# Linear attention folded into one matrix per core, and a feed-forward part divided between two sparse products

### Which function is being tuned?

```python
xn = _layernorm(x)
# graph part: three sparse products, each of the result of the last
Tx_1 = spmm(x);  out = x @ weight[0] + Tx_1 @ weight[1]
for k in (2, 3):
    Tx_2 = 2.0 * spmm(Tx_1) - Tx_0
    out = out + Tx_2 @ weight[k]
    Tx_0, Tx_1 = Tx_1, Tx_2
# attention part: 8 heads of 32 columns
Q = elu(x @ Wq) + 1.0;  K = elu(x @ Wk) + 1.0;  v = (x @ Wv) / L
KV  = einsum('nshd,nshv->nhdv', K, v)
Z   = 1.0 / (einsum('nlhd,nhd->nlh', Q, K.sum(axis=1)) + ATT_EPS)
msg = einsum('nlhd,nhdv,nlh->nlhv', Q, KV, Z) * L
msg = layernorm(msg.reshape(N, L, C) @ Wm, g1, b1)
h   = relu(concat([x, msg]) @ W1) @ W2        # the feed-forward part
msg = x + layernorm(h, g2, b2)
```

### Which lines change?

In product 0 the block-diagonal key-value sums `kv_bd` are transposed and multiplied by `Wm` once, before the first turn, giving `kv_m`. `k_sum` repeats the summed keys over the 32 columns of a head, so that the matmul for the denominators gives them in turned form (columns by nodes), as a 128x256 block. VectorE takes the reciprocal of the block and multiplies the turned queries by it, and one pair of matmuls with `kv_m` gives the message. The two transposes of each turn, ScalarE's copy of them and the matmul with `Wm` on them are gone.

In product 1 only even turns do a feed-forward tile (tile t, 25 of them). The odd tiles' feed-forward part moves to even turns of product 2 (tile t+1, 24 of them). Their layer norm is computed there per tile, by nine small VectorE steps and a square root on ScalarE (`measure_h2`), and their result stays in SBUF; even tiles still pass through DRAM. Some buffers are single in place of double. Product 2 loads `W1` and `W2` too.

```diff
@@ the tail of the turns, in pairs @@
+def halves(eng, turn):
+    for t in range(2):
+        turn(t, t, 0)
+    with eng.Fori(1, NT // 2 - 1) as it:
+        turn(it * 2, 0, it)
+        turn(it * 2 + 1, 1, it)
+    for t in range(NT - 3, NT):
+        turn(t, t % 2, t // 2)
@@ TensorE, product 0 @@
-                        ins = pe.matmul(bank[1][:, m * (P + HH):(m + 1) * (P + HH)], t_q[:, m * P:(m + 1) * P], kv_bd[:, m, :],
-                                        start=True, stop=True)
-                    ins.then_inc(S["att"], 1)
-                    dense(t, h, 7, 14)
-                    pe.wait_ge(S["msg"], t * 2 + 2)
-                    wait_past(pe, S["mtc"], t)
-                    turned(bank[2], t_row).then_inc(S["mt"], 1)
-                    dense(t, h, 14, KD)
-                    pe.wait_ge(S["mtc"], t + 1)
+                        ins = pe.matmul(bank[1][:, m * P:(m + 1) * P], k_sum[:, m, :], t_q[:, 0, m * P:(m + 1) * P], start=True, stop=True)
+                    ins.then_inc(S["den"], 1)
+                    dense(t, h, 7, KD)
+                    pe.wait_ge(S["qz"], t + 1)
                     wait_past(pe, S["kept"], t)
-                    times(bank[3][:, 0:C], lambda c: t_mt[:, c, :], lambda c: wm[:, c, :], CK).then_inc(S["m"], 1)
+                    times(bank[3][:, 0:C], lambda c: t_q[:, 1, c * P:(c + 1) * P], lambda c: kv_m[:, c, :], CK).then_inc(S["m"], 1)
                     gathered(t, h)
@@ TensorE, products 1 and 2 @@
+                def fed_dense(t, h, i):
+                    if h or isinstance(t, int) and t + k > NT:
+                        dense(t, h, 0, KD)
+                        return
+                    pe.wait_ge(S["norm"], i + 1)
...
+                    times(bank[2][:, 0:C], lambda c: t_hid[:, c, :], lambda c: w2[:, c, :], FK).then_inc(S["o"], 1)
                     dense(t, h, 14, KD)
+
+                def turn1(t, h, i):
+                    fed_dense(t, h, i)
                     gathered(t, h)
...
-                def turn2(t, h):
-
-                    dense(t, h, 0, KD)
+                def turn2(t, h, i):
+                    fed_dense(t, h, i)
                     if past(t, 1):
                         turn_x(t - 1)
                     gathered(t, h)
                     if past(t, 1):
                         gate(t - 1)
@@ TensorE, ahead of product 0's turns @@
+                if k == 0:
+                    for m in range(CK):
+                        ins = pe.transpose(bank[2][:, m * P:(m + 1) * P], kv_bd[:, m, 0:P], ident[:, :])
+                    ins.then_inc(S["folded"], 1)
+                    pe.wait_ge(S["w_in"], 32)
+                    pe.wait_ge(S["folded"], 2)
+                    for m in range(CK):
+                        ins = pe.matmul(bank[2][:, m * C:(m + 1) * C], kv_t[:, m, :], wm[:, m, :], start=True, stop=True)
+                    ins.then_inc(S["folded"], 1)
+                    pe.wait_ge(S["folded"], 4)
+                pe.wait_ge(S["w_in"] if k != 1 else S["l3_in"], 64 if k else 32)
+                if k == 2:
+                    pe.wait_ge(S["l3_in"], 64)
+                halves(pe, (turn0, turn1, turn2)[k])
@@ VectorE, product 0 @@
+                    dve.wait_ge(S["den"], t + 1)
+                    dve.tensor_scalar(t_den[:, 0, :], bank[1][:, 0:C], ATT_EPS, None, ALU.add).then_inc(S["z"], 1)
                     dve.wait_ge(S["z"], t * 2 + 1)
                     dve.reciprocal(t_den[:, 1, :], t_den[:, 0, :]).then_inc(S["z"], 1)
                     dve.wait_ge(S["z"], t * 2 + 2)
...
+                    wait_past(dve, S["m"], t)
+                    dve.tensor_tensor(t_q[:, 1, :], t_q[:, 0, :], t_den[:, 1, :], ALU.mult).then_inc(S["qz"], 1)
@@ VectorE, product 2: statistics of one odd tile @@
+                def measure_h2(t, i):
...
+                    dve.wait_ge(S["kept"], i + 1)
+                    step(dve.bn_stats(st[:, :], t_h2[:, 1, :]))
+                    step(dve.tensor_tensor(m, st[:, 1:2], st[:, 4:5], ALU.add))
...
+                    dve.sem_inc(S["h2_var"], 1)
+                    dve.wait_ge(S["h2_root"], i + 1)
+                    dve.sem_inc(S["h2_end"], 1)
+                    step(dve.reciprocal(r, q))
@@ SyncE @@
+                if k:
...
+                    sp.dma_start(w1[:, :, :], kpc(v["w1"])).then_inc(S["l3_in"], 16)
+                    sp.dma_start(w2[:, :, :], kpc(v["w2"])).then_inc(S["l3_in"], 16)
```

More of the change, by code:

```diff
@@ L1060, in product_block @@
         if k < 2:
+            extra = sb("extra", [P, C])
             u_row = sb("u_row", [P, 2, C])
-            t_col = sb("t_col", [P, 2, CK, P])
-            t_row = sb("t_row", [P, C])
-            t_mt = sb("t_mt", [P, CK, P])
             t_out = sb("t_out", [P, 2, C])
+        t_col = sb("t_col", [P, 2 if k == 0 else 1, CK, P])
+        t_row = sb("t_row", [P, C])
+        t_mt = sb("t_mt", [P, CK, P])
         if k == 0:
             wq, wm = sb("wq", [P, CK, C]), sb("wm", [P, CK, C])
-            t_exp, t_q, t_den = sb("t_exp", [P, C]), sb("t_q", [P, C]), sb("t_den", [P, 2, HEADS])
-        if k == 1:
+            t_exp, t_q, t_den = sb("t_exp", [P, C]), sb("t_q", [P, 2, C]), sb("t_den", [P, 2, C])
+            kv_t, kv_m, k_sum = sb("kv_t", [P, CK, P]), sb("kv_m", [P, CK, C]), sb("k_sum", [P, CK, P])
+        if k:
             w1, w2 = sb("w1", [P, 2 * CK, F2]), sb("w2", [P, FK, C])
             g1c, b1c = sb("g1c", [P, CK]), sb("b1c", [P, CK])
-            m_in = sb("m_in", [P, 2, C])
+            m_in = sb("m_in", [P, C])
             t_hid = sb("t_hid", [P, FK, P])
@@ L1075, in product_block @@
             t_h2 = sb("t_h2", [P, 2, C])
-            t_n = sb("t_n", [P, 2, C])
+            t_n = sb("t_n", [P, C])
             gain = sb("gain", [P, C])
-            bias = sb("bias", [P, 2, C])
+            bias = sb("bias", [P, C])
             wgate = sb("wgate", [P, CK, NE])
@@ L1081, in product_block @@
             x_col = sb("x_col", [P, CK, P])
+            h2_stat = sb("h2_stat", [P, 6])
+            h2_mean, h2_var, h2_rstd = sb("h2_mean", [P, NT]), var, sb("h2_rstd", [P, NT])
+            extra = flat(x_col)
         S = {n: sem(n) for n in ("w_in u_by_act u_by_dve first_out0 first_out1 u_out0 u_out1 p0 p1 p2 p3 adj0 adj1 gathered0 gathered1 hot_made dense chunked "
@@ L1086, in product_block @@
         if k == 0:
-            S.update({n: sem(n) for n in "q qmin qexp qdone att z msg mt mtc m".split()})
-        if k == 1:
-            S.update({n: sem(n) for n in "m_in0 m_in1 norm nt ntc h hc o".split()})
+            S.update({n: sem(n) for n in "q qmin qexp qdone den z qz m folded".split()})
+        if k:
+            S.update({n: sem(n) for n in "l3_in m_in norm nt ntc h hc o".split()})
         if k == 2:
-            S.update({n: sem(n) for n in "h2_in0 h2_in1 n0 n1 n2 n3 x_rowed xt xtc lg lgc".split()})
+            S.update({n: sem(n) for n in "h2_in n0 n1 n2 n3 x_rowed xt xtc lg lgc h2_steps h2_var h2_root h2_end".split()})
         rowtile = lambda d, t: d.rearrange("(t p) c -> t p c", p=P)[ds(t, 1)].rearrange("a p c -> (a p) c")
@@ L1154, in load_xt, with load_m, load_h2 @@
                     sp.dma_start(wide(t_col[:, h, :, :]), rowtile(xt_d, t)).then_inc(S[f"xt_in{h}"], 16)
[L1156 to L1160, removed]
+                def load_m(t):
+                    sp.dma_start(m_in[:, :], rowtile(m_d, t)).then_inc(S["m_in"], 16)
+                def load_h2(t):
+                    sp.dma_start(t_h2[:, 0, :], rowtile(h2_d, t)).then_inc(S["h2_in"], 16)
                 def store_u(t, h):
@@ L1164, in store_u, with store_m, store_h2 @@
                     sp.dma_start(rowtile(u_d[k + 1], t), u_row[:, h, :]).then_inc(S[f"u_out{h}"], 16)
-                def store_out(t, h):
+                def store_m(t, h):
                     sp.wait_ge(S["kept"], t + 1)
-                    sp.dma_start(rowtile(m_d if k == 0 else h2_d, t), t_out[:, h, :]).then_inc(S[f"out{h}"], 16)
-                for h in range(2):
[L1171 to L1176, removed]
+                    sp.dma_start(rowtile(m_d, t), t_out[:, h, :]).then_inc(S[f"out{h}"], 16)
+                def store_h2(t, i):
+                    sp.wait_ge(S["kept"], i + 1)
+                    sp.dma_start(rowtile(h2_d, t), t_out[:, 0, :]).then_inc(S["out0"], 16)
+                if k:
+                    load_m(k - 1)
+                    load_xt(k - 1, 0)
+                if k == 0:
+                    for h in range(2):
+                        load_xt(h, h)
+                if k == 2:
+                    load_h2(0)
+                for h in range(2):
                     load_adj(h, h)
@@ L1179, in _, with turn @@
                 load_term(0, 0)
-                def turn(t, h, loads=True):
+                def turn(t, h, i):
+                    loads = not isinstance(t, int) or t < NT - 2
                     if k == 0 and loads:
@@ L1190, in turn @@
                         store_u(t - 1, 1 - h)
[L1191 to L1197, removed]
```

(164 more changed lines are left out.)

43 lines of the change are left out of this document (13 added, 30 removed).

### Where does the old version spend its time?

One profiled execution on the slowest core, in us unless ns is written; L12 is line 12 of the kernel. 1 busy time (PEld: TensorE's weight loads), 2 busy tenths in 40 slices (PEclk: granted clock), 3 DMA queues, 4 the chain that ended last, 5 costly groups with the idle time before them and its releaser, 6 DMA issues. The chain is left out here.

```text
span 3604.2 us, 64553 instructions
## 1 busy us (share of the span) xinstructions
PE 3129.7 (87%) x22317; PEld 2684.8 (74%) x22317; DVE 1575.7 (44%) x3318; ACT 835.1 (23%) x2139; POOL 1785.2 (50%) x1760
## 2 busy tenths in 40 slices
PE   1834999949999999699999999899999994899985
PEld 1732555529999999699999999778888883799984
DVE  7887777753332333322121121243333336445446
ACT  4302555541111111211111111110000004333332
POOL 1010000017777777456556565477777772455550
PEclk9999999969999999899999999999999997999997
DMA  0022333345565555345455554455555552644336
GB/s 11 1 82 87 137 142 139 136 171 187 185 188 185 182 188 188 129 158 162 156 161 158 159 159 156 129 165 169 174 174 173 173 165 78 209 144 107 106 98 216
DMA packets 275541, 530.65 MB, mean 147 GB/s; under 512 B 45674, under 2 KB 178558, under 8 KB 275412
## 3 DMA queue, kind: packets, MB, share of 16 engines
q1 hardware_dynamic: 178532, 292.89, 23.7%
q0 software_dynamic: 81472, 222.21, 20.1%
q10 hardware_dynamic: 15408, 14.03, 2.0%
HBM read 409.44 MB, written 119.51 MB: 147 GB/s over the span
## 5 line engine op out<-in xcount | busy, mean ns | idle before, releaser
L1231 POOL DMA_INDIRECT prod_rows<-u_rows,cols x1470 | 1486.1, 1011 | 1211.4 <-issue 973.9
L1497 PE MATMUL bank<-prod_parts,prod_adj 128*128 128x256 bf16 x9261 | 1075.8, 274 | 19.5 <-DMA prod_adj<-adjacency 17.1
L1497 PEld LDWEIGHTS bank<-prod_parts,prod_adj 128*128 128x128 bf16 x9261 | 908.8, 99 | 134.5 <-issue 16.3
L1506 PE MATMUL bank<-prod_rows,prod_hot 128*128 128x256 f32 x2940 | 667.4, 382 | 49.8 <-DMA prod_rows<-u_rows,cols 47.4
L1506 PEld LDWEIGHTS bank<-prod_rows,prod_hot 128*128 128x128 f32 x2940 | 554.0, 191 | 132.7 <-issue 30.0
L1399 DVE SCALAR_TENSOR_TENSOR rows_a<-bank,back,prod_term 128x256 f32 (+1 forms) x98 | 47.4, 484 | 775.5 <-PE bank L1506 775.5
L1399 DVE SCALAR_TENSOR_TENSOR rows_b<-bank,back,prod_term 128x256 f32 (+1 forms) x49 | 23.7, 484 | 636.0 <-PE bank L1506 636.0
L1337 DVE TENSOR_TENSOR prod_hot<-locs,iota 128x1280 f32<-128x1280 f32 (+1 forms) x147 | 218.2, 1485 | 3.3 <-issue 2.9
L1993 PEld LDWEIGHTS bank<-expert_col,expert_w_tile 128*128 128x128 f32 x1696 | 199.0, 193 | 6.2 <-issue 3.5
L1993 PE MATMUL bank<-expert_col,expert_w_tile 128*128 128x128 f32 x1696 | 199.8, 276 | 2.4 <-DVE expert_w_tile L1947 1.9
L2002 PE MATMUL bank<-expert_w,expert_hid_t 128*128 x848 | 200.7, 380 | 0.0
(11 more groups left out here) (375 smaller groups left out, 3735.7 us busy)
## 6 DMA issues: line engine op xcount, KB each, us to landing
prod_adj<-adjacency SPq DMA_DIRECT2D x147, 672.0 KB
adjacency<-first_made SPq DMA_DIRECT2D x49, 672.0 KB, 3.0
prod_rows<-u_rows,cols POOLq DMA_INDIRECT x1470
expert_w<-in_L_ffn_w SPq DMA_DIRECT2D x32, 512.0 KB, 7.7
expert_b<-in_L_ffn_b ACTq DMA_DIRECT2D x106, 128.0 KB, 4.0
term_rows<-first_t_term SPq DMA_DIRECT2D x49, 256.0 KB, 2.0
prod_t_col<-xt_rows SPq DMA_DIRECT2D x98, 128.0 KB, 2.4
prod_term<-term_rows SPq DMA_DIRECT2D x98, 128.0 KB
```

The source lines that it names most:

```text
L1231: pool.indirect_dma_start(rows[:, t % 2, i, :], None, u_d[k], bass.IndirectOffsetOnAxis(ap=cols[:, t * WIN + i:t * WIN + i + 1], axis=0)). ...
L1497: ins = pe.matmul(bank[6 + h][:, 0:C], adj[:, h, j * P:(j + 1) * P], parts_[:, j, m, :], start=j == 0 and m == 0, stop=False)
L1506: ins = pe.matmul(bank[6 + h][:, 0:C], hot[:, i, :], rows[:, h, i, :], start=False, stop=i == WIN - 1)
```

### How fast was the old version?

| what | before |
|---|---|
| median of 3 runs | 3605.72 us (3603.28 to 3606.42) |
| the profiled execution | 3605.87 us, span 3604.2 us |
| PE busy | 3129.7 us (87%) |
| POOL busy | 1785.2 us (50%) |
| DVE busy | 1575.7 us (44%) |
| ACT busy | 835.1 us (23%) |
| gathers, line 1231, all three products | 1470, 1486.1 us busy, 1211.4 us idle before |
| dense matmuls, line 1497 | 9261, 1075.8 us busy |

### What happened to the run time?

The kernel now needs 1.4% less time.

| what | before | after |
|---|---|---|
| median of 3 runs | 3605.72 us | 3555.25 us (3552.04 to 3558.19) |
| ratio | | 0.9861, 95% interval 0.9839 to 0.9884 |
| the profiled execution | 3605.87 us, span 3604.2 us | 3558.19 us, span 3556.5 us |
| VectorE busy | 1575.7 us | 1694.7 us |
| TensorE busy | 3129.7 us | 3108.5 us |

The kernel is 50.5 us faster by the medians.

The account below looks back on a forecast made before the run. TensorE was taken to bound products 0 and 1, GpSimd's gathers product 2. From 3606 us, 49 us (idle time filled) and 15 us (transposes) came off and 10 us (folding, weight loads) was added: 3552 us, range 3532 to 3574 us.

Parts of the forecast that it names:

- Which engine holds which product: Sparse products: TensorE bounds products 0 and 1, busy 600 of 600 us; ten gathers likely floor product 2 at about 13 us.
- What product 1 loses: Product 1: moving 24 feed-forward tiles of 5.57 us takes away 134 us, leaving pairs of turns at 27.9 us.
- How much longer product 2 becomes: Product 2: 720 us of TensorE work against 635 us before, so it gets 85 us longer.
- The folded attention: Product 0: the two transposes go, about 0.3 us of real occupancy a turn, 15 us less.
- The costs ahead of the products: Folding before the first turn costs about 5 us, loading both weights ahead of product 2 about 5 us.
- VectorE's longer chains stay hidden: Product 2's added chain lies behind dense and gathered matmuls; product 0's wide reciprocal hides behind the rest of dense.
- The feared slower side: Wide reciprocal and per-tile statistics hold TensorE 1 us each turn of products 0 and 2: 98 us more, 3650 us; slower 0.03.

### Why was the prediction right, and which of its terms were mis-sized?

The main cause is settled: TensorE sets the pace of the first two sparse products, but before the change GpSimd set it in the last, where ten gathers made a turn 13.0 us long and TensorE's own work was only 11.8 us. Moving 24 of 49 feed-forward tiles there fills that idle time: product 1 became 132.5 us shorter and product 2 only 73 us longer, together 59.5 us less. Some 13 us of that were lost again on the ways into the two products. With the split alone, product 0 left as it was, the kernel took 3560.59 us where the kernel before took 3605.82 us, and the gathered matmuls' wait fell from 49.8 to 0.0 us. The proof from the other side: one gather in ten left out of product 2, with all of TensorE's work kept, made the kernel before take 3551.04 us, with product 2 shorter by 60.1 us, and changed nothing in the kernel after (3556.21 us).

- **Which engine holds which product (TensorE the first two, GpSimd's gathers the last): right.** It was read from stretches inside each product, not from the page's 50% for GpSimd and 87% for TensorE. A gather's mean in product 2 is 456.54 / 454 = 1.01 us, and 0.30 us pass before each, so ten take 13.1 us.
- **What product 1 loses: right, in part by luck.** 24 tiles of 5.57 us, 134 us, were forecast; the product fell from 802.4 to 669.9 us, 132.5 us less. A pair of turns takes 669.9 / 24 = 27.9 us, as forecast, above the gathers' 26 us. The 5.57 us came from a turn of 11.15 us without a tile: TensorE's turn in product 2, taken as 11.96 us, less 0.8 us estimated for the gate. Measured, these are 11.78 and 0.57 us. The two errors cancel: a turn of product 1 without a tile took 11.20 us (1710.69 to 1721.89 in TensorE's timeline after the change), so a tile costs 16.72 - 11.20 = 5.52 us.
- **How much longer product 2 becomes: right in kind, too large.** 85 us were forecast. It grew by 67.6 us between first and last `finish`, and the first turn's feed-forward tile, some 5.5 us, lies ahead of that: 73 us. The step that failed is TensorE's own turn of 11.96 us, taken as busy share times turn (0.924 x 12.95). The records show too little of a wait as idle time: a turn that waited was 13.01 us long and one that did not 11.77 us, 1.24 us apart, with 1.00 us shown as idle. With no wait left TensorE's turn measured 11.78 us, and 49 x 0.18 = 9 us of the 12 us are explained by it. The other 3 us lie in the product's last turn before the change, outside the stretch that was read: it took 16.0 us (2971.4 to 2987.4) where the turns ahead of it took 13.
- **The folded attention: right in sign, too large.** 0.3 us a turn, 15 us, were forecast for the two transposes, from records of 0.38 us a turn. They occupied TensorE for 0.22 us (904.06 to 904.28 in its timeline before). The turn fell by just that, from 13.62 to 13.40 us, 10.7 us in all, and the fold alone was worth 4.9 us by the medians (3600.88 us) and 7.6 us by the ratio, after what it costs ahead of the product. Little more would be had there, since GpSimd waited for TensorE only 13.7 us in 45 turns after the change: the gathers are 0.3 us a turn from setting the pace of product 0 too.
- **The costs ahead of the products: too small.** 5 us were forecast for the folding and 5 us for loading both weights ahead of product 2. The first cost 2.6 us. The way into product 1 grew by 3.6 us, which was not foreseen: it took 49.4 to 50.6 us in the three profiled kernels without the split and 51.7 to 53.3 us in the five with it, and the cause is open. The way into product 2 grew by 15.3 us, of which 5.5 us are the first turn's feed-forward tile, so 10 us are new waiting. VectorE there first normalizes a message tile that lands behind the weights and only then starts the split of the rows into bf16 parts, and ScalarE gets to the feed-forward part only after that split (2223.8 us, where its last piece of the split ends at 2220.6 us). With the weights loaded last, the stretch was 3.3 us shorter (53.2 against 56.5 us), which leaves most of the new waiting where it was.
- **VectorE's longer chains stay hidden: right.** The feared slower side was 1 us a turn from the wide reciprocal and the per-tile statistics. TensorE is busy for 600 of 600 us in products 0 and 2 after the change. In product 2 the nine steps end at 2411.5 us and `finish` starts at 2415.1 us, after a wait of 3.7 us for TensorE.

The errors nearly cancel. Against the forecast, product 2 came out 12 us better; product 0 gained 4 us less and product 1 1.5 us less, the ways into products 2 and 1 cost 5 and 4 us more, and the folding 2.4 us less. So it is in part luck that the total came out so near. The median of 3555.25 us lies 3 us from the forecast of 3552 us. The last stretch, to the end, was 6.4 us longer in the profiled execution, though nothing in it is changed; over the kernels run here it lay between 614.5 and 624.1 us, whatever the change, so nothing ties the 6.4 us to the change.

### What carries over to other kernels?

When equal loops follow each other and each carries another side job, find the limit of every loop by itself; work moved from a loop that TensorE holds into one that gathers hold is free up to the idle time there (here 13.0 - 11.8 us a turn), and by this account what is moved beyond that costs what it saved. By estimate, 11 tiles of 5.5 us would have filled the 60 us here as well as 24 did; that was not run. The quick test is to thin out the suspected stream while the other engine's work stays: if the time falls by the whole idle time, the stream was the limit (here by 60 us in product 2). Take an engine's own pace from turns without waits, not from busy share times turn, and count what a new job needs before the first turn (weights, a first tile, a place in each engine's order), since nothing hides it there.

### What did the runs show of the hardware that was not expected?

VectorE's reciprocal is far dearer per element than the plain operations beside it. In product 0 after the change, from 830 to 1430 us (count, busy us, mean ns):

```profile
L1497 DVE RECIPROCAL prod_t_den<-prod_t_den 128x256 f32<-128x256 f32 x45 | 78.9, 1753 | 1.5
...
L1500 DVE TENSOR_TENSOR prod_t_q<-prod_t_q,prod_t_den 128x256 f32<-128x256 f32 x45 | 19.1, 425 | 1.6
```

1753 ns for 128x256 against 425 ns for a product of the same shape, 4.1 times as much; the 8 columns of before took 203 ns, so a further column costs (1753 - 203) / 248 = 6.3 ns. The Trainium skill says in "VectorE: DVE Perf Modes", section "First, the fixed hardware budget", that the reciprocal is an iterative divide with a repeat count of 8 on the pipe that does an addition in one slice; the trace agrees in that it costs several times a plain operation. It stayed hidden here: TensorE had the rest of `dense` to do meanwhile and was busy for 600 of 600 us.

Also, a stream that is 10% too slow is not seen at once: product 2's first turns of the kernel before ran at 11.8 us on the lead that the two row buffers held, and only then at the gathers' pace.
